# A state-space scan on 64 channels by two halves of the states, with dt*u*B on TensorE and the product with C on GpSimd

**Trace summary.** How to read it: one execution, slowest core, us unless ns; L and a number is a source line. 1 busy time by engine, 2 the same in 40 slices (tenths; PEclk the granted TensorE clock), 3 DMA queues, 4 the chain that set the end, 5 groups by cost and what they waited for, 6 DMA issues and landing times.

```text
span 79.8 us, 1209 instructions; the slowest of 8 cores (75.3 to 79.8 us)
## 1 busy us (share of the span) xinstructions
PE 68.2 (85%) x420; PEld 54.1 (68%) x420; DVE 43.7 (55%) x102; ACT 36.6 (46%) x105; POOL 15.9 (20%) x27
## 2 busy tenths in 40 slices
PE   5985775999999999397998977687999999999950
PEld 2261463969996856294868775676763899999930
DVE  0000203024814999999999999999856264002220
ACT  0600029504539899968687585800022068633000
POOL 2000010001100083777382819200000000000000
PEclk9999997555569999999999999999999999999999
DMA  2989999999899620000000000000000000000000
GB/s 17 299 119 225 258 233 252 188 221 246 194 289 208 237 125 14 0 4 4 0 0 0 8 0 0 0 0 0 0 0 0 0 8 0 0 0 0 0 0 29
DMA packets 1671, 6.34 MB, mean 79 GB/s; under 512 B 434, under 2 KB 822, under 8 KB 1442
## 3 DMA queue, kind: packets, MB, share of 16 engines
q1 hardware_dynamic: 1328, 6.12, 31.8%
q10 hardware_dynamic: 338, 0.15, 1.6%
HBM read 6.22 MB, written 0.06 MB: 79 GB/s over the span
## 4 chain that ended last, share of the span: by engine, by line
PE 46%; DVE 24%; DMA 12%; issue 9%; ACT 4%; ACTq 1%; DVEq 0%
DMA s<-in_small 12%; DVE hb L684 11%; PE P L411 10%; PE P L241 8%; PE P L426 7%; PE P L323 6%; DVE hb L691 5%; PE P L188 4%; PE P L232 4%; ACT a L522 2%; PE P L379 2%; PE P L385 1%; ACT b_all L507 1%; PE P L260 1%; DVE sp_sum L630 1%
## 5 line engine op out<-in xcount | busy, mean ns | idle before, releaser
L323 PE MATMUL P<-hb,cst 128*128 128x152 f32 x96 | 16.2, 306 | 4.3 <-DVE hb L691 4.3
L323 PEld LDWEIGHTS P<-hb,cst 128*128 128x128 f32 x96 | 13.0, 189 | 6.9 <-DVE hb L691 6.9
L522 ACT ACTIVATE P<-dt,Aneg 128x148 f32<-128x148 f32 x36 | 11.9, 373 | 3.7 <-DVE hb L684 3.6
L684 DVE TENSOR_TENSOR_SCAN hb<-P,hb 128x456 f32<-128x456 f32 x12 | 13.0, 1084 | 0.0
L807 POOL TENSOR_TENSOR hb<-du,b_all 128x456 f32<-128x456 f32 x10 | 11.3, 1151 | 7.8 <-PE P L323 6.1
L188 PE MATMUL P<-zeros 128*128 128x512 bf16 x36 | 11.4, 441 | 0.9 <-POOL zeros L771 0.9
L691 DVE TENSOR_TENSOR hb<-hb,P 128x456 f32<-128x456 f32 (+1 forms) x18 | 9.5, 551 | 0.1
L411 PE MATMUL P<-t2T,w_s 96*128 96x76 f32 x72 | 8.5, 276 | 0.0
L411 PEld LDWEIGHTS P<-t2T,w_s 96*128 96x128 f32 x72 | 8.2, 192 | 0.2 <-DVE t2T L735 0.2
L188 PEld LDWEIGHTS P<-zeros 128*128 128x128 bf16 x36 | 3.8, 111 | 4.4 <-issue 1.6
L241 PEld LDWEIGHTS P<-xfb,wmin_s 96*128 96x128 f32 x24 | 6.1, 335 | 0.6 <-issue 0.6
(11 more groups left out here) (110 smaller groups left out, 76.6 us busy)
## 6 DMA issues: line engine op xcount, KB each, us to landing
w_s<-in_w SPq DMA_DIRECT2D x2, 1728.0 KB, 22.8
xw_s<-in_xw SPq DMA_DIRECT2D x2, 402.0 KB, 5.1
wmin_s<-in_w_min SPq DMA_DIRECT2D x1, 576.0 KB, 11.3
fuse_s<-in_w_fuse SPq DMA_DIRECT2D x1, 432.0 KB, 8.5
win_s<-in_w_in SPq DMA_DIRECT2D x1, 291.8 KB, 9.4
wide_s<-in_wide SPq DMA_DIRECT2D x1, 171.0 KB
wxp_s<-in_w_xp SPq DMA_DIRECT2D x1, 162.0 KB, 11.7
cst<-in_consts ACTq DMA_DIRECT2D x1, 65.0 KB, 6.8
```

What stands on the lines that cost most here:

```text
L323: last = mm(Y[c], lhsT=ident, rhs=hb[:, n % HB, j], start=False, stop=(closes and j == PIECES[k][1] - 1))
L522: last = A(dst[:, j, :, 1:], dt[:, c].rearrange("p (q l) -> p q l", q=SEQS)[:, :, 1:], ACT.Exp, scale=Aneg[:, col:col + 1])
L684: V.tensor_tensor_scan(states(n, m), decay.rearrange("p n q l -> p (n q l)"), src, 0.0, ALU.mult, ALU.add)\
```

**Old kernel.**

| | value |
|---|---|
| time, median of 3 runs | 78.63 us (78.33 to 81.9) |
| profiled execution, span of its slowest core (core 1) | 79.8 us |
| spans of the 8 cores in it | 75.3 to 79.8 us |
| granted TensorE clock, core 1 and core 3, as a share of full speed | 0.936 and 1.000 |
| spans of core 1 and core 3 | 79.8 and 75.8 us |
| PE (TensorE) busy | 68.2 us, 85% |
| PEld (weight loads) busy | 54.1 us, 68% |
| DVE (VectorE) busy | 43.7 us, 55% |
| ACT (ScalarE) busy | 36.6 us, 46% |
| POOL (GpSimd) busy | 15.9 us, 20% |
| chain that ended last: the load of the small constants | 12% of the span |

**Task.**

```python
xconv = conv_b + sum(conv_w[:, k] * xpad[:, k:k + L, :] for k in range(4))
u = silu(xconv)
dtx, Bm, Cm = split(u @ xproj_w.T, [12, 28])
dt = softplus(dtx @ dt_w.T + dt_b)
A = -exp(A_log)
h_t = exp(dt_t * A) * h_{t-1} + dt_t * Bm_t * u_t        # h: (batch, d, n), over the tokens t
y_t = sum_n h_t * Cm_t
y = (y + u * Dp) * silu(z)
out = y @ out_w.T                                         # for each direction; then @ bm_out_w.T
```

**Modification.** The scan's layout: a partition holds one of 64 channels and one of two halves of the states, so a tile is one state of a half for 64 channels, for one direction (76 values), and the directions (r) are scanned apart. There are 9 pieces of 2 or 3 states of a half, each scanned once for each direction: 18 scans of 304 or 456 values as before. TensorE makes all of dt\*u\*B: for each piece 16 matmuls with weights of 38 x 64 on quarters of the array, into one of two pairs of banks. dt is duplicated into the new layout in PSUM by matmuls (`dup_dt`), and ScalarE reads it there for the decays, 48 activations as before. C is spread in float32 (`fill_c`) and copied to SBUF. GpSimd does 17 of the 18 products with C and makes the diagonals of B. The sums over states go to half the columns of the array, 96 matmuls. The backward direction is reversed when it is gated, and both directions are added up in the output projection (6 matmuls for 3, and no additions on VectorE). The rows 128 to 191 of the expert layer's first weights are laid on two halves of the partitions, so that two matmuls with 64 rows stand side by side. The constants are one load now, issued third; the three-part split of B and C is gone, and the amounts of filler differ.

```diff
-PIECES = [(0, 3), (3, 3), (6, 2)]
+HALVES = 2
+TILES = CHUNKS * NH * 2
+PIECES = [(0, 0, 2), (0, 2, 3), (0, 5, 3), (1, 0, 3), (1, 3, 3), (1, 6, 2), (2, 0, 3), (2, 3, 3), (2, 6, 2)]
 NP = len(PIECES)
...
+FILL = {"loads": 10, "ln1": 8, "xT": 2, "xfb": 2, "proj": 2, "dt": 1, "duT": 3, "b": 4, "ln2": 11, "t2T": 1}
...
+                for i in range(GROUP):
+                    for r in range(2):
+                        last = mm(P[1][64 * r:64 * r + 64, i * STATE:(i + 1) * STATE],
+                                  lhsT=u[:, c, (r * GROUP + i) * LEN:][:, 0:64], rhs=wxp_s[:, c, STATE:2 * STATE],
+                                  start=(c == 0 and i == 0), stop=(c == CHUNKS - 1), skip_group_check=True)
+                if c == 0:
+                    fuse_out(1)
...
+            def fill_c(bank, g0, m):
+                for g in range(m):
+                    for i in range(HALVES):
+                        row = i * NH + g0 + g
+                        last = mm(P[bank][64 * i:64 * i + 64, g * STOK:(g + 1) * STOK],
+                                  lhsT=ident[0:STATE, row:row + 1].broadcast_to([STATE, 64]), rhs=proj[0:STATE],
+                                  start=True, stop=True)
+                last.then_inc(s["c_full"], 1)
+            def dup_dt(c):
+                pe.wait_ge(s["dt_made"], 1 if c == 0 else 2)
+                for j in range(2):
+                    for i in range(HALVES):
+                        last = mm(P[DUP_BANK[c]][64 * i:64 * i + 64, j * STOK:(j + 1) * STOK], lhsT=ident[:, 64 * j:64 * j + 64],
+                                  rhs=dt[:, c], start=True, stop=True)
+                last.then_inc(s["dup_full"], 1)
             def du_back(c, m):
                 pe.wait_ge(s["du_made"], 1 if c == 0 else 2)
...
+                for k in range(m):
+                    for i in range(GROUP):
+                        for r in range(2):
+                            col = (k * GROUP + i) * 128
+                            last = mm(P[BACK_BANK[c]][64 * r:64 * r + 64, col:col + 128],
+                                      lhsT=du[:, c + k, (r * GROUP + i) * LEN:][:, 0:64], rhs=ident, start=True, stop=True)
                 last.then_inc(s["duT_full"], 1)
...
+            def scan_in(n):
+                c, g0, m = PIECES[n]
                 pe.wait_ge(s["duT_made"], 1 if c == 0 else 2)
...
+                if n >= 2:
+                    pe.wait_ge(s["h_made"], 2 * (n - 1))
+                for j in range(2):
+                    for q in range(GROUP):
+                        for r in range(2):
+                            for i in range(HALVES):
+                                dst = b_bank(n, r)[64 * i:64 * i + 64, 0:2 * m * TOK].rearrange("p (g j t) -> p g j t", g=m, j=2)
+                                seq = slice(64 * r, 64 * r + LEN)
+                                last = mm(dst[:, :, j, q * LEN:(q + 1) * LEN], lhsT=duT[seq, c, q, 64 * j:64 * j + 64],
+                                          rhs=diagB[seq, q, i, g0:g0 + m], start=True, stop=True)
                 last.then_inc(s["b_full"], 1)
...
+            def sum_states(n, r):
+                c = PIECES[n][0]
+                t0, m = tiles(n)
+                if (n, r) == (NP - 1, 1):
+                    pe.wait_ge(s["p_made_dve"], 1)
+                else:
+                    pe.wait_ge(s["p_made_pool"], 2 * n + r + 1)
+                for t in range(m):
+                    last = mm(Y[c][64 * (t % 2):64 * (t % 2) + 64, r * TOK:(r + 1) * TOK], lhsT=stack, rhs=h[:, r, t0 + t],
+                              start=False, stop=(n == LAST[c] and t >= m - 2), skip_group_check=True)
                 last.then_inc(s["y_full"], 1)
...
+            fill_c(*C_PARTS[0])
             pe.wait_ge(s["wf_made"], 2)
...
+            fill_c(*C_PARTS[1])
+            dup_dt(0)
             du_back(0, 1)
-            keep_clock("duT", 5)
+            fill_c(*C_PARTS[2])
+            pe.wait_ge(s["diagB_made"], 1)
             scan_in(0)
-
-            pe.wait_ge(s["sp_sum_made"], 2)
             pe.wait_ge(s["diagD_made"], CHUNKS)
+            pe.wait_ge(s["c_made0"], 1)
             open_y(0)
             open_y(1)
...
+            pe.wait_ge(s["c_made2"], 1)
+            pe.wait_ge(s["sp_sum_made"], 2)
+            pe.wait_ge(s["diagB_made"], 2)
+            scan_in(1)
+            dup_dt(1)
+            pe.wait_ge(s["c_made1"], 1)
             du_back(1, 2)
...
+            for n in range(NP):
+                if n + 2 < NP:
+                    scan_in(n + 2)
+                if n == NP - 2:
+                    pe.wait_ge(s["xin_b_made"], 1)
+                    pe.wait_ge(s["a_made"], LAST[1] + 1)
+                    mm(mo, lhsT=identT, rhs=xin_b[:], start=True, stop=False)
+                for r in range(2):
+                    sum_states(n, r)
+                if n == LAST[0]:
+                    pe.wait_ge(s["a_made"], LAST[0] + 1)
+                    dup_dt(2)
+                    pe.wait_ge(s["duT_made"], 2)
                     open_y(2)
...
+                for r in range(2):
+                    pe.wait_ge(s["yg_made"], (1 if c < 2 else 3) + r)
+                    last = mm(mo, lhsT=yg[:, c, r], rhs=wf[:, c], start=False, stop=(c == CHUNKS - 1 and r == 1))
...
+                if e == EXPERTS - 1:
+                    pe.wait_ge(s["gate_in"], 1)
                 for f in range(FPE):
                     col = (e * FPE + f) * 128
+                    mm(up(e, f), lhsT=w1_s[:, col:col + 128], rhs=t2T[:, 0], start=(f % FH == 0), stop=False,
+                       skip_group_check=True)
...
+                for i in range(FH):
+                    col = W1_TAIL + (e * FH + i) * 128
+                    for top in range(2):
+                        rows_k = slice(64 * top, 64 * top + 64)
+                        last = mm(up(e, top * FH + i), lhsT=w1_s[rows_k, col:col + 128], rhs=t2T[rows_k, 1],
+                                  start=False, stop=(i == FH - 1), skip_group_check=True)
...
-            act.wait_ge(ld["small"], 16)
-            A(Aneg[:], s128[:, C_ALOG:C_D], ACT.Exp).then_inc(s["a_log_exp"], 1)
             act.wait_ge(s["eps_made"], 1)
             inverse_root(1, mv1, rstd1)
+            act.wait_ge(ld["consts"], 16)
+            A(Aneg[:], s128[:, C_ALOG:C_D], ACT.Exp).then_inc(s["a_log_exp"], 1)
             act.preload_act_table_set(SILU)
-            act.wait_ge(ld["consts"], 16)
...
+            def keep_duT():
+                act.wait_ge(s["duT_full"], 2)
+                A(duT[:, 1:].rearrange("p c q n -> p (c q n)"), P[BACK_BANK[1]][:], ACT.Copy).then_inc(s["duT_made"], 1)
+            def keep_c(i):
+                bank, g0, m = C_PARTS[i]
+                act.wait_ge(s["c_full"], i + 1)
+                A(C_s[:, :, g0:g0 + m].rearrange("p r g t -> p g r t"),
+                  P[bank][:, 0:m * STOK].rearrange("p (g r t) -> p g r t", g=m, r=2), ACT.Copy).then_inc(s[f"c_made{i}"], 1)
+            def decays(n):
+                c = PIECES[n][0]
+                t0, m = tiles(n)
+                act.wait_ge(s["dup_full"], c + 1)
+                for t in range(t0, t0 + m):
+                    src = P[DUP_BANK[c]][:, t % 2 * STOK:(t % 2 + 1) * STOK].rearrange("p (r q l) -> p r q l", r=2, q=GROUP)
+                    last = A(a[:, :, t, :, 1:], src[:, :, :, 1:], ACT.Exp, scale=Aneg[:, t:t + 1])
                 last.then_inc(s["a_made"], 1)
...
+                V.tensor_tensor(du[:, c:c + m, 0:STOK], dt[:, c:c + m], u[:, c:c + m, 0:STOK], ALU.mult).then_inc(s["du_made"], 1)
+            def scan(n, r):
+                t0, m = tiles(n)
                 dve.wait_ge(s["a_made"], n + 1)
...
+                dve.wait_ge(s["b_full"], n + 1)
+                V.tensor_tensor_scan(h[:, r, t0:t0 + m].rearrange("p t k -> p (t k)"),
+                                     a[:, r, t0:t0 + m].rearrange("p t q l -> p (t q l)"),
+                                     b_bank(n, r)[:, 0:m * TOK], 0.0, ALU.mult, ALU.add).then_inc(s["h_made"], 1)
             def gate_y(c0, c1, n):
...
+                dve.wait_ge(s["y_full"], 2 * n + 2)
+                y = P[6 if c0 == 0 else 7][:, 0:(c1 - c0) * STOK].rearrange("p (c r t) -> p c r t", r=2, t=TOK)
+                gate = sz[:, c0:c1].rearrange("p c (r t) -> p c r t", r=2)
+                V.tensor_tensor(yg[:, c0:c1, 0], y[:, :, 0], gate[:, :, 0], ALU.mult).then_inc(s["yg_made"], 1)
+                V.tensor_tensor(yg[:, c0:c1, 1, ::-1], y[:, :, 1], gate[:, :, 1], ALU.mult).then_inc(s["yg_made"], 1)
             step_in(0, 1)
+            bank, g0, m = C_PARTS[0]
+            dve.wait_ge(s["c_full"], 1)
+            V.tensor_copy(C_s[:, :, g0:g0 + m].rearrange("p r g t -> p g r t"),
+                          P[bank][:, 0:m * STOK].rearrange("p (g r t) -> p g r t", g=m, r=2)).then_inc(s["c_made0"], 1)
             dve.wait_ge(s["sp_e_made"], 2)
             V.tensor_scalar(sp_w[:, 1:], sp_e[:, 1:], 1.0, -1.0, ALU.add, ALU.add).then_inc(s["sp_w_made"], 1)
```

(178 more changed lines are left out.)

292 lines of the change are left out of this document (79 added, 213 removed).

**Forecast.** It took TensorE's 480 passes (20.6 us) to bound the scan stage, VectorE and GpSimd allowing about 19 us. Terms -3.0, +1.3, -1.5, +0.8, -2.0 and -0.8 sum to -5.2 us; forecast 73.4 us, between 69.5 and 79.5 us.

**Outcome.** The kernel now needs 5.3% more time.

The kernel got slower: 82.55 us, the median of 4 runs (82.2 to 82.91), against 79.92 us for the kernel before, the median of its 4 runs (78.33 to 81.9). Runs in which one of the chip's two dies was disturbed are left out of the ratio, which is 1.053 (95% interval 1.046 to 1.061) and so lies above the 1.033 of the medians. The forecast was 73.4 us.

A forecast was written before the change was run, and what follows sets the result against it.

The forecast's parts named there:

- 43 ns for each of TensorE's 480 passes: Scan stage: 144 quarter products and 96 half-width sums, 480 passes, estimated at 20.6 us in all; no row proved it.
- The forecast's own milder rival: Scan stage: TensorE's passes take 55 ns each and the kernel 79 us; no separate chance given.
- The stronger one: Scan stage: quarters hardly overlap, 480 passes at 82 ns take 39 us, kernel near 91 us; no separate chance given.
- the 12 passes of 16 columns: Earlier profile rows: 12 passes took 0.99 us, 82 ns each, on the whole array; the source of the 82 ns price.
- Scans stay, products move: Scan stage: VectorE keeps 17.6 us of scans while GpSimd takes the products with C, 17.7 us beside them.
- a forecast of 3.0: Scan stage: shrinks by 3.0 us from 23.6 us, as TensorE's passes take 20.6 us.
- The entry grows by 1.3 us: Scan stage's entry: dt duplicated, du back through 8 passes and a copy, second dt sum before first scan: +1.3 us.
- Behind the last product 1.5 us less: End of the scan stage: 8 short passes replace the 16 that took 2.60 us: -1.5 us.
- output projection 0.8 us more: Output projection: six products instead of three: +0.8 us.
- Up-projections 2.0 us less: Expert layer: half of the up-projections pair up, saving a quarter of 8.5 us: -2.0 us.
- The wait for a load ahead of the first norm: First normalization: no longer waits for a load of constants: -0.8 us.
- the gain is not 5.2 us: Whole kernel: the forecast's terms sum to -5.2 us.

**Why the prediction was wrong.**

The kernel was forecast at 73.4 us and took 82.55 us. The main cause is TensorE's clock. In the kernel after, every core fell to half clock (1.2 GHz and not 2.4) at 23 to 26 us and stayed there for 7 to 24 us; the slowest core, which had 23.9 us of it, ended 7.1 us behind the one that had least. Nine fillers put back between 19 and 26 us, six of them ahead of the fall, and nothing else changed, kept the clock up on 15 of 16 cores in two executions. The one in which no core fell took 75.91 us, beside 77.83 us for the fastest of the kernel before on the same chip; the other took 79.28 us, by the one core that fell.

**The step that failed: 43 ns for each of TensorE's 480 passes in the scan stage, 20.6 us in all, with the loss of the clock put at nothing.** At full clock the price was high enough. Quarters do overlap: 32 quarter passes took 0.94 to 0.98 us with 114 columns and 0.69 us with 76, and 24 sums on half the columns 0.94 us. By these, 192 x 30 + 96 x 22 + 192 x 39 ns = 15 us. At half clock the same sets took 1.73, 1.22 and 1.72 us, and the sum is 192 x 54 + 96 x 38 + 192 x 72 ns = 28 us, or 58 ns a pass, more than the 23.6 us that the whole stage had taken. The stage grew to 27.15 us on the slowest core; with the clock held it took 20.47 us. That this comes so near the 20.6 us is luck: the passes need 15 us, and the stage ends with GpSimd's last 12 products, back to back for 12.75 us. The forecast's own milder rival, 55 ns a pass and 79 us, came near the size but blamed slow quarters; it knew of no clock. The stronger one, 82 ns a pass if quarters hardly overlap, is refuted. Its price was read off too high as well: the 12 passes of 16 columns were busy for 0.99 us, but TensorE's next work began 0.84 us after their start, 70 ns for each, and their weights had 76 columns, not the whole array's; and with its 39 us the sum comes to 92 us, not 91.

**Why the clock was not foreseen.** The forecast does not mention the clock, and so took the full clock of the old scan stage for granted. The diff shows the loss: 13 of the fillers stood from the x-projection to the start of the scans, and 2 were left, while narrow products came in there. Taking 11 of them out of the old kernel let all eight cores fall at 23 to 31 us too. That did not lengthen it (79.45 and 81.49 us, beside 81.05 to 83.0 us), since VectorE paced its scans: 23.64 us for the stage with a part at half clock, 23.63 at full. The change made a harmless loss costly, by moving the pace to TensorE.

The Trainium skill, in "TensorE: Matmul & The Clock Gate", Part 1, says that the gate has two levels, 1.2 and 2.4 GHz, and that activity releases the throttle; the granted clock here, 0.50 or 1.00, agrees. Its section "Why this matters for your kernels" ties drops inside a kernel to gaps between bursts of matmuls. Here the measurement differs: on the slowest core TensorE was busy for 10.96 of the 11 us from 12 to 23 us, and the clock fell right behind.

**Scans stay, products move: right.** VectorE's scans took 16.9 us (forecast 17.6), GpSimd's 17 products 17.8 us (forecast 17.7). With the clock held the stage shrank from 23.63 to 20.47 us, by 3.2 us, for a forecast of 3.0, though not for the reason given, as said above.

**The entry grows by 1.3 us: the right way, and less.** From the first dt to the first scan it went from 2.97 us to 4.45 us at full clock, but 0.76 us of that are three of the nine fillers. Without fillers it took 3.8 us on the core that fell last, so it grew by 0.7 to 0.8 us; on the slowest core, at half clock, it took 5.5 us.

**Behind the last product 1.5 us less, output projection 0.8 us more: the sizes right, the place misread.** At full clock the last 16 passes of sums took 0.82 us and not 2.60, the projection 2.12 us and not 1.23. But in the kernel before the 2.60 us, from 54.60 us on, did not lie behind the last product; the last scan and the last product ran within them:

```profile
55.01 0.77 DVE L684 TENSOR_TENSOR_SCAN hb<-a,P 128x304 f32<-128x304 f32 x1
55.89 0.47 DVE L691 TENSOR_TENSOR hb<-hb,P 128x304 f32<-128x304 f32 x1
```

**Up-projections 2.0 us less: too much.** At full clock they went from 8.21 to 6.76 us. 36 passes with 64 rows took 2.47 us, 69 ns each, where one with all 128 rows takes 109 to 124: a pair on two halves costs more than one whole pass.

**The wait for a load ahead of the first norm: gone, as forecast, but it bought nothing.** ScalarE now began the norm's root 0.1 us behind its input on every core; in the kernel before it began 0.8 us behind on core 3, 1.9 us on the slowest core, 0.1 to 2.8 us over all. But the time was lost again before the first dt, in a stretch that the forecast put at nothing. From the start of the input projection to the first sum of dt the kernel before took 9.77 us (core 3, at full clock; its rows stand first), the kernel after 12.24 us (core 2, still at full clock, and the same on all eight; its rows stand second):

```profile
13.88 1.55 PE L232 MATMUL P<-xinT,win_s 96*96 96x76 f32 x16 [0.28 <-DVE xinT L586]
...
23.65 0.32 DVE L644 TENSOR_TENSOR dt<-sp_sum,sp_w 128x152 f32<-128x152 f32 x1
```

```profile
11.47 1.55 PE L220 MATMUL P<-xinT,win_s 96*96 96x76 f32 x16
...
23.71 0.32 DVE L636 TENSOR_TENSOR dt<-sp_sum,sp_w 128x152 f32<-128x152 f32 x1
```

About half of it lies ahead of the copy of the x-projection's result (8.34 us for 7.04), half behind (3.90 for 2.73), where VectorE's first step of the softplus took 1.09 us for 0.24. No run took this apart.

**So with the clock held the gain is not 5.2 us either.** The time is then 1.9 us below the kernel before. The 2.5 us ahead of dt are the largest missing term; six of the nine fillers add 0.55 us to them (12.79 us), the other three 0.76 us behind, and the up-projections gave 0.5 us less. The sum had also started from executions that half clock had lengthened (10 us of it on the slowest core of the profiled one): on the chip of the nine fillers, cores of the kernel before at full clock had spans of 74.9 to 76.7 us, and with the fillers 72.6 to 74.1 us.

What stays open: how much of the fall belongs to the missing fillers and how much to the narrow products. In the old layout missing fillers are enough; in the new one, three fillers at the moment of the fall and seven behind it kept 29 of 48 cores up, and six ahead of it and three at it 15 of 16. Narrow products were never tried with everything else alike.

**What to carry to other kernels.**

Before work is moved to TensorE, work out its cost at both clocks, and count the filler work that the same diff takes away: the old trace's clock belongs to the old work. An engine off the critical path can lose half its clock unnoticed; whoever puts it on the path inherits that loss. In a kernel on many cores compare cores with and without a fall first. Here that one view told a slower design from a faster one at the wrong clock, as the same scan stage took 27.15 us with the clock lost and 20.47 us with it held.

**What the runs showed of the hardware.**

- TensorE can be granted half clock though its records show hardly a rest: 10.96 of 11 us busy ahead of the fall, and 20.00 of 20 us (26 to 46 us) after it, at 0.50. On that core half clock lasted for 23.9 us.
- The same program on eight cores, in two profiled executions, falls at nearly the same moment (22 to 26 us) and stays low for 6.8 to 23.9 us, so the slowest core carries the worst draw. All 8 executions of it, in two sets of four, ended within 82.2 to 82.9 us, since at least one core in eight always drew a long one (mean clock 0.851 to 0.853). A fall of 6.8 us cost the core that had it little: it ended at 73.7 us, among the 72.6 to 74.1 us of cores that kept their clock with nine fillers.
- Products on different quarters overlap well: at full clock a pass of 114 columns lasts 264 ns on average and one ends every 30 ns, and one of 76 columns every 22 ns, where passes of 76 columns on the whole array end every 109 to 124 ns. The Trainium skill, "TensorE: Matmul & The Clock Gate", Part 3, says that small matmuls on different parts of the array run at once; the trace agrees.
- Sums on the two column halves with all 128 rows gained less: 39 ns for a pass of 76 columns.
